# Keeping the second weights of an expert layer in SBUF instead of bringing them per tile

### Which function is being tuned?

```python
x = x + 0.5 * L0_ffn(layernorm(x))     # 24 experts, 512 wide
x = x + L0_attn(layernorm(x))          # linear attention
x = x + 0.5 * L0_ffn(layernorm(x))
x = x + 0.5 * L1_ffn(layernorm(x))     # 8 experts, 256 wide, one shared
x = x + L1_attn(layernorm(x))          # causal attention
x = x + 0.5 * L1_ffn(layernorm(x))

def L1_ffn(hidden):
    probs = softmax(flat @ router_w + router_b)
    topk_probs, topk_idx = top_k(probs, 2)
    h1 = gelu(einsum('td,edh->teh', flat, rw1) + rb1)
    expert_out = einsum('teh,ehd->ted', h1, rw2) + rb2     # rw2: the second weights
    mixed = einsum('ted,te->td', expert_out, weights)
    return (gelu(flat @ sw1 + sb1) @ sw2 + sb2) + mixed
```

### What does the change do?

`L1` is marked as `kept`: its second weights are loaded once, by one transfer (`load_second`), behind the first weights in `blocks`, whose block grows by `hidden` words (from 320 to 576 words, for 8 experts). The stages `bring` of `L1` no longer move anything, and SyncE no longer reads the names of the tiles for `L1`. TensorE's second product of `L1` reads the weights inside the block that the register names. VectorE's `r_send` waits for the last second product of the round before rather than for the last transfer. The table `EARLIER` has other entries, so the order on all engines is another one in all four rounds.

```diff
-        self.block = hidden + P // 2
+        self.block = hidden + P // 2 + (hidden if kept else 0)
...
-L0 = Layer("l0", 24, 512, 1)
-L1 = Layer("l1", 8, 256, 2)
+L0 = Layer("l0", 24, 512, 1, False)
+L1 = Layer("l1", 8, 256, 2, True)
...
-        "regs": [[(PE, 0.1, 0.7)], [(SY, 1.2, 0.1)]],
+        "regs": [[(PE, 0.1, 0.7)]] if layer.kept else [[(PE, 0.1, 0.7)], [(SY, 1.2, 0.1)]],
...
+                    if layer.kept and unit > units[0]:
+                        yield Await([("l1", s, p, unit - LOAD_GROUPS * per_group)])
                     yield from self.stage("regs", s, p, unit // per_group)
                 ev = Ev("bring", s, p, unit)
+                if layer.kept:
+                    self.mark(ev)
+                    continue
                 yield Take(self.second, [ev], layer.unit)
...
-EARLIER = {(PE, "ca_k"): 1, (PE, "la_qk"): -1, (PE, "shared2"): -3, (PE, "la_vg"): -3, (VE, "shared2"): -1, (PE, "turn_g"): 1,
-           (VE, "r_share"): 2, (VE, "r_top"): 1, (PE, "split_0"): 3, (PE, "la_second"): -3, (PE, "r_rank"): 0.5,
-           (PE, "ca_out"): 2}
+EARLIER = {(GP, "scatter"): 1, (PE, "turn_g"): -0.5, (VE, "r_page"): -0.5, (PE, "la_qk"): 3, (PE, "shared2"): -2,
+           (PE, "la_mix"): -2, (VE, "score"): -0.5, (VE, "r_norm"): -2, (VE, "r_share"): 2, (VE, "r_soft"): 3,
+           (VE, "shared2"): -3}
...
-                t.wait_ge(*second_landed[plan.second.at[bring]].after(bring))
+                if layer.kept:
+                    t.wait_ge(second_loaded, 16)
+                else:
+                    t.wait_ge(*second_landed[plan.second.at[bring]].after(bring))
...
+                    block = block_for(ev, j)
+                    select = block_parts(block, H)[2]
+                    second = block[:, H + P // 2:] if layer.kept else second_mem[plan.second.at[bring]][:, j * H:(j + 1) * H]
...
-                        m = t.do.matmul(out, hid[:, at], second[:, at], start=False, stop=(c == C - 1))
+                        m = t.do.matmul(out, hid[:, at], second[:, c * P:c * P + P], start=False, stop=(c == C - 1))
...
-                    last = Ev("bring", ev.s, ev.p - 1, LAYER[ev.p - 1].units * (team_before(ev, ev.i) + 1) - 1)
-                    v.wait_ge(*second_landed[plan.second.at[last]].after(last))
+                    v.wait_ge(*names_read(Ev("l2", ev.s, ev.p - 1, LAYER[ev.p - 1].units * (team_before(ev, ev.i) + 1) - 1)))
...
+                elif ev.kind == "load_second":
+                    dst = blocks[L1][:, :].rearrange("p (e c) -> p e c", e=L1.E)[:, :, L1.H + P // 2:]
+                    y.do.dma_start(dst, w2_1.rearrange("e p h -> p e h")).then_inc(second_loaded.sem, 16)
```

More of the change, by code:

```diff
@@ L43, with __init__ @@
 class Layer:
-    def __init__(self, name, experts, hidden, teams):
+    def __init__(self, name, experts, hidden, teams, kept):
+        self.kept = kept
         self.name, self.E, self.H, self.teams = name, experts, hidden, teams
@@ L197, in work @@
         "load_x": [copied(210)], "load_const": [copied(90)], "load_tables": [copied(500)], "load_weights": [copied(880)],
-        "load_half": [copied(200)], "load_select": [copied(600)],
+        "load_half": [copied(200)], "load_select": [copied(600)], "load_second": [copied(1000)],
         "load_bias": [copied(300)], "load_cut": [copied(300)], "bias": [[(SC, 2.4, 0.1), (VE, 1.2, 0.1)]],
@@ L490, in prepare @@
         yield Sleep(self.now + 30.0)
-        for kind, i in (("load_tables", 0), ("load_weights", 0), ("load_select", 1)):
+        for kind, i in (("load_tables", 0), ("load_weights", 0), ("load_select", 1), ("load_second", 1)):
             yield from load(kind, 0, i)
@@ L708, in second @@
             yield from self.stage("l2", s, p, unit, {PE: lambda: self.give(self.hid, Ev("l1", s, p, unit))})
-            self.give(self.second, bring)
+            if not layer.kept:
+                self.give(self.second, bring)
             if layer is L0 and LAYER[p + 1] is L1 and unit == units[-1]:
@@ L855, in block_parts @@
 def block_parts(words, hidden):
-    v = words.bitcast(F16)
+    v = words[:, 0:hidden + P // 2].bitcast(F16)
     return v[:, 0:hidden], v[:, hidden:2 * hidden], v[:, 2 * hidden:2 * hidden + P]
@@ L1046, in macaron_program @@
         second_landed = landing("second_landed", plan.second)
+        second_loaded = Loaded("second_loaded")
         y_stored = landing("y_stored", plan.y)
@@ L1412, in layer2 @@
                 l1, bring, group = Ev("l1", *ev[1:]), Ev("bring", *ev[1:]), Ev("out", ev.s, ev.p, first // BT)
-                second = second_mem[plan.second.at[bring]]
                 hid, ob = hid_mem[plan.hid.at[l1]], bank_of(group)
                 t.wait_ge(*hidden_gelu[ev.s].after(l1))
-                t.wait_ge(*second_landed[plan.second.at[bring]].after(bring))
+                if layer.kept:
+                    t.wait_ge(second_loaded, 16)
+                else:
+                    t.wait_ge(*second_landed[plan.second.at[bring]].after(bring))
                 t.wait_ge(*bias_split.after(BIAS_DONE))
@@ L1420, in layer2 @@
                     out = ob[:, D * ((first + j) % BT):D * ((first + j) % BT) + D]
-                    select = block_parts(block_for(ev, j), H)[2]
+                    block = block_for(ev, j)
+                    select = block_parts(block, H)[2]
+                    second = block[:, H + P // 2:] if layer.kept else second_mem[plan.second.at[bring]][:, j * H:(j + 1) * H]
                     t.do.matmul(out, select, bcol("b2_0" if layer is L0 else "b2_1"), start=True, stop=False)
@@ L1877, in route_end, with names_read @@
                 v.do.tensor_scalar(ej, ej, float(E - 1), None, ALU.min).then_inc(experts_counted[ev.s].sem, 1)
+            def names_read(last):
+                if LAYER[last.p].kept:
+                    return expert_out[last.s].after(last)
+                bring = Ev("bring", *last[1:])
+                return second_landed[plan.second.at[bring]].after(bring)
             def route_send(ev):
@@ L2192, in bring_second @@
                 H, slot = layer.H, plan.second.at[ev]
-                w2 = (w2_0 if layer is L0 else w2_1).rearrange("e p h -> p e h")
+                w2 = w2_0.rearrange("e p h -> p e h")
                 old = plan.second.before[ev]
```

### What does the profiler show before the change?

One profiled execution on the slowest core, in us unless ns is written; L12 is line 12 of the kernel. 1 busy time (PEld: TensorE's weight loads), 2 busy tenths in 40 slices (PEclk: granted clock), 3 DMA queues, 4 the chain that ended last, 5 costly groups with the idle time before them and its releaser, 6 DMA issues.

```text
span 1171.1 us, 26677 instructions
## 1 busy us (share of the span) xinstructions
PE 953.7 (81%) x8696; PEld 811.7 (69%) x8696; DVE 570.8 (49%) x2226; ACT 476.2 (41%) x814; POOL 497.0 (42%) x519
## 2 busy tenths in 40 slices
PE   4747889988988679998999898886799879988770
PEld 2327779866887657887888788763677747877660
DVE  7866400065772256761156201568773776863022
ACT  3323334348534257534344233341426334643220
POOL 0540540360035460055352533566634445366565
PEclk9887999999999899999989899997999899999885
DMA  9755989973576754576964699834457345547983
GB/s 306 226 161 159 270 226 236 197 182 90 129 197 190 186 145 113 143 192 196 224 167 127 177 237 219 207 84 134 112 133 165 95 115 129 140 123 199 223 199 85
DMA packets 278655, 200.19 MB, mean 171 GB/s; under 512 B 146112, under 2 KB 233536, under 8 KB 278400
## 3 DMA queue, kind: packets, MB, share of 16 engines
q1 hardware_dynamic: 262144, 164.90, 55.4%
q0 software_dynamic: 16384, 33.59, 10.1%
HBM read 115.56 MB, written 55.57 MB: 146 GB/s over the span
## 4 chain that ended last, share of the span: by engine, by line
PE 56%; issue 11%; DVE 11%; another core or an unknown queue 7%; ACT 7%; DMA 4%; SPq 2%; POOL 1%; ACTq 0%; DVEq 0%; POOLq 0%
PE bank L1425 20%; PE bank L1405 5%; PE bank L1403 5%; PE bank L1404 5%; PE bank L1291 4%; PE bank L1244 3%; DMA turned<-rows 2%; PE bank L1253 2%; PE bank L1422 2%; PE bank L1263 2%; PE bank L1220 2%; PE bank L1233 2%; PE bank L1301 1%; POOL got L2123 1%
## 5 line engine op out<-in xcount | busy, mean ns | idle before, releaser
L1425 PE MATMUL bank<-second,hid 128*128 128x128 f32 x2560 | 384.1, 292 | 12.6 <-issue 12.3
L2123 POOL DMA_INDIRECT got<-y_l,slot_index x256 | 245.6, 959 | 292.5 <-DMA y_l<-y 119.8
L1425 PEld LDWEIGHTS bank<-second,hid 128*128 128x128 f32 x2560 | 335.5, 199 | 24.0 <-issue 21.9
L1575 ACT ACTIVATE hid<-bank 128x512 f32<-128x512 f32 x320 | 187.7, 597 | 403.0 <-PE bank L1405 230.2
L2103 POOL DMA_INDIRECT rows<-rows_sent,slot_index x192 | 187.4, 976 | 337.2 <-issue 158.3
L1403 PE MATMUL bank<-turned,blocks_l 128*128 128x128 f16 x1280 | 247.5, 226 | 47.6 <-DMA turned<-rows 24.2
L1405 PE MATMUL bank<-turned,blocks_l 128*128 128x128 f16 x1280 | 248.1, 225 | 7.3 <-issue 7.1
L1404 PE MATMUL bank<-turned,blocks_l 128*128 128x128 f16 x1280 | 247.0, 225 | 7.6 <-issue 7.5
L1921 DVE SCALAR_TENSOR_TENSOR x_res<-got,share,x_res 128x128 f32<-128x128 f32 x256 | 77.2, 348 | 357.8 <-DMA got<-y_l,slot_index 352.6
L1403 PEld LDWEIGHTS bank<-turned,blocks_l 128*128 x1280 | 130.0, 102 | 66.3 <-issue 63.0
L1404 PEld LDWEIGHTS bank<-turned,blocks_l 128*128 x1280 | 129.3, 101 | 16.8 <-issue 13.0
(11 more groups left out here) (208 smaller groups left out, 1222.6 us busy)
## 6 DMA issues: line engine op xcount, KB each, us to landing
second<-in_w_dram SPq DMA_DIRECT2D x243, 256.0 KB, 2.9
y_l<-y SPq DMA_DIRECT2D x104, 256.0 KB
second<-in_w_dram SPq DMA_DIRECT2D x192, 128.0 KB
got<-y_l,slot_index POOLq DMA_INDIRECT x256
rows<-set SPq DMA_DIRECT2D x1, 3584.0 KB, 16.4
rows<-set SPq DMA_DIRECT2D x7, 512.0 KB
rows<-rows_sent,slot_index POOLq DMA_INDIRECT x192
hid<-in_w_dram SPq DMA_DIRECT2D x9, 256.0 KB
```

Source lines behind the costliest of these rows:

```text
L1425: m = t.do.matmul(out, hid[:, at], second[:, at], start=False, stop=(c == C - 1))
L1575: m = a.do.activation(hid, hb[:, :], ACT.Gelu, scale=1 / (X_SCALE * W_SCALE))
L2123: d = g.do.indirect_dma_start(got_mem[slot][:, col:col + D], None, y_dram[layer][s][layer.team(ev.i)], at)
```

### How long did it take before?

| | |
|---|---|
| time, median of 3 runs | 1165.66 us (1159.52 to 1169.42) |
| the profiled execution, its time and span | 1172.38 us, span 1171.1 us |
| mean granted TensorE clock | 0.932 |
| PE busy | 953.7 us (81%) |
| DVE busy | 570.8 us (49%) |
| POOL busy | 497.0 us (42%) |
| ACT busy | 476.2 us (41%) |
| PE busy in the first 100 us, 1000 to 1100, the last 71 us | 52.30, 85.23, 33.87 us |
| HBM read and written | 115.56 MB and 55.57 MB |

### What happened to the run time?

The kernel now needs 1.4% more time.

The kernel after takes 1182.45 us (median of 10 runs, 1175.5 to 1186.9), the kernel before 1167.36 us (10 runs, 1159.52 to 1178.32). The ratio is 1.0135, with a 95% interval of 1.0106 to 1.0164: slower by 1.35%, where 1150 us was forecast, 1.3% less than the 1165.66 us known then. The ratios here are worked out from the single runs, and differ by up to 0.2% from the quotient of the medians.

What follows compares the result with a forecast made beforehand. TensorE was taken to bound the kernel, busy 953.7 of 1171.1 us. Gains of 7 us (issues), 3 us (sooner fetches) and 5 us (middle) made 15 us, with nothing for register addresses: 1150 us, between 1129 and 1172 us 8 times in 10.

Steps and rivals of the forecast that it cites:

- TensorE bounds the kernel, and its waits are what can be gained: Whole kernel: TensorE busy 953.7 of 1171.1 us, no product removed; gains lie in second-layer waits, above all the tail.
- can give or cost some 10 us: All engines: the other ranks reorder every engine, giving or costing some 10 us; called the main uncertainty.
- The forecast's own rival: TensorE runs dry between rounds, or 384 register additions cost 19 us: about 1182 us; slower by over 1% had chance 0.14.
- so I count nothing: Second products: register addresses cost nothing, since first products have them and their matmuls start 0.05 us apart.
- 15 us in all: Second layer and tail: removed transfers give 7 us for issues, 3 us for sooner fetches, 5 us in the middle.
- The 7 us for the issues: Last 58 us before TensorE's end: SyncE's transfer issues are 12.1% of the chain, 7 us, counted as gain.

### Why was the prediction wrong?

The main cause of the slower time is the new order of the first expert layer's rounds, which the new table of shifted ranks brings along, while the change leaves their data path alone. With the table of before given back to these two rounds alone, and all else as in the changed kernel, the kernel took 1.0014 of the time before instead of 1.0135: 1.2%, some 14 us (0.8 to 1.6% by the intervals). The reverse step, the new table in these two rounds of a kernel that otherwise has the old order and no transfers, cost 0.6% (1.0082 against 1.0026; 0 to 1.1% by the intervals). So the cause is shown, and its size lies between 7 and 14 us. The traces agree in kind: the first layer ends at 716 to 720 us in the three profiled kernels with its new order and at 707 to 714 in the five with the old one. In the changed kernel, of 9 us lost by then (716 against 707), 4 are lost up to the last copy of the first round (389 us against 385) and 6 in the first stream's second round (181 us against 175), in which the largest wait ends; the third stretch takes 1 less.

In the new order GpSimd's scatter of the first stream's second-round rows begins at 340.57 us instead of 333.64 and its last issue is at 390.98 instead of 383.04, so that TensorE waits for the fetched rows for 11.54 us instead of 7.16. The three kernels with the new order there show this wait at 11.5 to 12.2 us, and the five with the old order at 7.0 to 7.7. Where the other 5 us of the medians lie is not located, and neither is which entry of the table delays the scatter; the new table has one for the scatter itself, which was not tried alone. The first layer's weight transfers of 256 KB differ as well: from issue to landing they take 5.9 to 6.8 us in the median in the three kernels with the new order and 2.9 to 3.9 in the five with the old one. Whether that is a cause of the loss or only goes with the order is not shown.

- **TensorE bounds the kernel, and its waits are what can be gained.** It held for losses: the costly part was a longer wait between rounds. But the forecast looked for the change in the second layer and in the tail, and left the first layer's rounds out. It also took TensorE's busy time as given, since no product is taken away, and that rose by 10.1 us for the same matmuls. The granted clock goes with the wait. In the 24 us around it (376 to 400 us before, 380 to 404 after) the clock is 0.86 before and 0.72 in the changed kernel, means between the levels of 2.4 and 1.2 GHz. In 24 us placed alike around this wait it is 0.72 in the two other kernels with the new order and 0.79 to 0.86 in the four others with the old one. The Trainium skill (TensorE: Matmul & The Clock Gate, Terms) prices a stretch at the lower level as its time times the part of the clock that is held back; by that rule the difference here is 0.14 of 24 us, an estimate of 3.4 us. Over the whole span the same rule gives an estimate of some 13 us (0.078 of 1181.9 less 0.068 of 1171.1); the trace has the 10.1 us of added busy time beside it, which the additions share in.

- **The order "can give or cost some 10 us", and stood in the sum as nothing.** This is the step that failed. The table is part of the change like any other, and the sum put it at zero; in this kernel its part for the first layer's rounds alone cost some 14 us of the whole time, by the larger of the two measurements. The same table in the kernel before, with nothing else changed, cost 2.8%, over 30 us. The forecast's own rival, TensorE running dry between the rounds or held up by register additions, at about 1182 us, is near what came, 1182.45. That it is so near is luck: its figure was worked out from 19 us for the additions, which cost 5 to 8, and the larger part came from the order.

- **Addresses from registers: "so I count nothing", because the first product has them at 0.05 us between matmuls.** A term of the sum that was sized wrong. The additions are 384 at 46 ns median, 17.7 us of sequencer time, and part of it shows. With a constant address in place of the register, all else equal, the kernel took 0.9962 instead of 1.0026 of the time before: 0.64%, 7.6 us by the ratios and 4.6 us by the medians. The forecast took the spacing of one unit for a rule. In the kernel before, the groups of three first products start 0.17 us apart in the unit that was read, but 0.24 and 0.25 us apart in another (957.02, 957.26, 957.51), with 0.22 to 0.23 us for each matmul in both. A direct trace of the new additions is small. In the second layer, at full clock, the second product starts over 0.03 us later than usual behind the product that adds its bias in 28 to 34 of some 180 pairs in the five kernels with the additions, and in 1 to 3 of as many in the three without; that comes to about 1 us. How the rest of the 5 to 8 us comes about is open.

- **The transfers, "15 us in all".** The step from the missing issues to the time failed in the tail, and the term was over three times too large. The transfers are gone and the issues with them (12.1% of the chain in the last 58 us before TensorE's end, now none). But with the order of before and constant addresses the whole kernel gained 0.38%, 4.5 us (0.05 to 0.7% by the interval), and the rounds of the second layer took 431 us instead of 436. None of that shows in the tail: in those 58 us TensorE is busy for 43.50 us before, for 42.95 without the transfers, and for 42.91 without the additions as well. The fetches did not land sooner either. The three longest landings in the chain take 4.35 to 4.73 us before and 4.27 to 4.89 in the kernel with the old order and no transfers, though the DMA traffic there fell from 206 to 136 GB/s. SyncE's time went into another wait: in its fixed order it comes to the store of a result, which waits for ScalarE's copy, and it waits for that copy for 9.1 us before and for 37.8 us in that kernel; first before, then that kernel (total us, times, longest):

```profile
SPq L2226 <- ACT y L1585: 9.1, 2, 7.1
```

```profile
SPq L2242 <- ACT y L1592: 37.8, 8, 7.0
```

  The chain of that stretch has the landing of fetched rows at 23.7% before and at 23.9% there. The 7 us for the issues were in the chain, but they were not the only thing that held the fetches back. This wait alone does not tell what did: in the changed kernel, whose second layer has the new order, SyncE waits for the copy for 36.9 us too, and yet the landing is down to 6.6% of the chain and TensorE is busy for 46.73 of the 58 us.

In the second layer of the changed kernel the parts cancel: it takes 435 us against 436. The missing transfers gave about 5 us. The additions took 5 to 8 us by the times of the whole kernel and 9 in the traces (440 against 431 us with the old order). The new order there gave some of it back, since the two kernels with both the additions and the new order in the second layer take 435 and 437 us, and the two with the additions and the old one 440 and 439. What is left is the loss in the first layer's rounds, and 3 us in the last gathers (31 us against 28). Of the 32 us between the forecast of 1150 and the measured 1182.45, the order is thus up to some 14, the transfers that gave too little some 10, and the additions 5 to 8.

### What carries over to other kernels?

A change that comes with a new global order is two changes: time the data path with the old order (here 1.0026 of the time before), and then give the old order back to one stage at a time (here 1.2% from the first layer alone). The new order in the old kernel says less, since it may suit only the new data path: here it cost 2.8%. Where one table of priorities serves several stages, look for the loss in the stages that the change does not touch; a cut of the span at the stage ends shows it. A part of the critical chain that is taken out need not come back as time: here the issues were 7 us of the last 58 us before TensorE's end, and with them gone and the order kept, TensorE was no busier there.

### What did the runs show of the hardware?

An addition to a register on TensorE's sequencer takes 46 ns (384 of them, median). With the additions the kernel took 1.0026 of the time before and 0.9962 without, and the cost is not seen as idle time of TensorE: in the L1 rounds that was 71.6 us with them and 71.1 without, while the busy time for the same matmuls was 368.42 us and 359.90, most of the difference in stretches at the lower granted clock. The same kernel (before) took 1167.36, 1180.76 and 1168.61 us as the median in three sets of runs, 1.1% apart, nearly as much as the whole effect under study; only ratios taken on one chip decide here.
